# Layer 1 cross attention: score pieces of the first and third unit as 64-row products, side by side on the array

## The diff under test

The query operand of a unit holds zeros outside its heads' 32 partitions each. Unit 0 (rows of the first two heads) uses only partitions 0 to 63, unit 2 only 64 to 127; unit 1 uses both halves. The pieces of units 0 and 2 now contract over their 64 partitions alone. The order within a round changes from unit after unit to: unit 0, unit 2, unit 1 for one range of keys, then the same for the next range. In a step, two pieces are now issued behind its first transposed tile and the third behind its third tile, where there was one behind each of the first three. The banks go by the running number of the piece. No instruction is added or taken away.

```diff
+HALF1 = {0: (0, P // 2), FULL1 - 1: (P // 2, P)}
...
         def piece1(n):
-            return *ROWS1[n // NP], n % NP
+            r, u = ROWS1[n // NP]
+            if r is None:
+                return r, u, n % NP
+
+            m = n - NP * FIRST1[r]
+            return r, (0, FULL1 - 1, 1)[m % FULL1], m // FULL1
...
-            return min(PIECES1, AHEAD1 + NP * (t // STEP1) + min(NP, t % STEP1 + 1))
+            return min(PIECES1, AHEAD1 + NP * (t // STEP1) + (2 if t % STEP1 < STEP1 // 2 else NP))
...
-                    last = pe.matmul(ps[:, j, 0:k1 - k0], qf[:, r, u * P:(u + 1) * P], kst[:, r, k0:k1],
+                    p0, p1 = HALF1.get(u, (0, P))
+                    last = pe.matmul(ps[:, n % NP, 0:k1 - k0], qf[p0:p1, r, u * P:(u + 1) * P], kst[p0:p1, r, k0:k1],
                                      start=True, stop=True)
...
-                dve.tensor_reduce(negmin3[:, slot1(n), j:j + 1], ps[:, j, 0:k1 - k0], AX.X, ALU.max)\
+                dve.tensor_reduce(negmin3[:, slot1(n), j:j + 1], ps[:, n % NP, 0:k1 - k0], AX.X, ALU.max)\
```

More of the change, by code:

```diff
@@ L304, in piece1 @@
         def piece1(n):
-            return *ROWS1[n // NP], n % NP
+            r, u = ROWS1[n // NP]
[3 more added lines that the diff above has]
+            return r, (0, FULL1 - 1, 1)[m % FULL1], m // FULL1
         def slot1(n):
-            r, u = ROWS1[n // NP]
+            r, u, _ = piece1(n)
             return REST_SLOT if r is None else QUADS * (r % 2) + u
@@ L747, in s1_piece @@
                         pe.wait_ge(load[f"kst{q}"], 16 * 3 * QUADS)
-                elif r is not None and r > 0 and u == 0 and j == 0:
+                elif r is not None and r > 0 and n == NP * FIRST1[r]:
                     pe.wait_ge(b["q_p"], 4 + r)
@@ L752, in s1_piece @@
                     for q in range(ROUNDS):
-                        last = pe.matmul(ps[:, j, 0:k1 - k0], qrest[:, q, :], kst[:, q, k0:k1],
+                        last = pe.matmul(ps[:, n % NP, 0:k1 - k0], qrest[:, q, :], kst[:, q, k0:k1],
                                          start=q == 0, stop=q == ROUNDS - 1)
                 else:
-                    last = pe.matmul(ps[:, j, 0:k1 - k0], qf[:, r, u * P:(u + 1) * P], kst[:, r, k0:k1],
+                    p0, p1 = HALF1.get(u, (0, P))
+                    last = pe.matmul(ps[:, n % NP, 0:k1 - k0], qf[p0:p1, r, u * P:(u + 1) * P], kst[p0:p1, r, k0:k1],
                                      start=True, stop=True)
```

## The computation

```python
cq = heads(ci @ cq_w, NH, CHD)            # 16 heads of 8, 100 queries
ck, cv = jnp.split(encoder_outputs @ ckv_w, 2, axis=-1)   # 1444 keys
scores = einsum('bhqd,bhkd->bhqk', q * scale, k)
p = softmax(scores, axis=-1)
cctx = einsum('bhqk,bhkd->bhqd', p, v)    # then @ cdense_w
```

## The kernel as it stood

| | |
|---|---|
| median of three runs | 223.36 us |
| profiled execution | 224.05 us, span of the slowest core 222.3 us |
| PE busy | 208.2 us (94%) |
| DVE busy | 129.9 us (58%) |
| ACT busy | 124.9 us (56%) |
| granted TensorE clock, core 1 | 0.994 of full speed |

### Its profile

One profiled execution on the slowest core, in us unless ns is written; L12 is line 12 of the kernel. 1 busy time (PEld: TensorE's weight loads), 2 busy tenths in 40 slices (PEclk: granted clock), 3 DMA queues, 4 the chain that ended last, 5 costly groups with the idle time before them and its releaser, 6 DMA issues.

```text
span 222.3 us, 4232 instructions; the slowest of 8 cores (220.2 to 222.3 us)
## 1 busy us (share of the span) xinstructions
PE 208.2 (94%) x1623; PEld 169.5 (76%) x1623; DVE 129.9 (58%) x337; ACT 124.9 (56%) x277; POOL 30.8 (14%) x46
## 2 busy tenths in 40 slices
PE   7799899999999999999999999999999799999892
PEld 6797788879978978898996687567777557858491
DVE  0349986568669748314047829897881403255663
ACT  3357866727649955524454963067688543054943
POOL 3006910200000320075000005700000000000000
PEclk9999999999999999999999999999999999999997
DMA  5984999920000000012434432697000000000000
GB/s 94 271 255 117 377 338 318 271 85 0 0 3 0 0 0 3 0 46 37 70 62 67 70 60 45 212 310 242 3 0 4 3 0 0 4 0 0 0 3 18
DMA packets 9238, 18.82 MB, mean 85 GB/s; under 512 B 1946, under 2 KB 6530, under 8 KB 8706
## 3 DMA queue, kind: packets, MB, share of 16 engines
q1 hardware_dynamic: 9218, 18.55, 30.0%
HBM read 16.22 MB, written 0.10 MB: 73 GB/s over the span
## 4 chain that ended last, share of the span: by engine, by line
PE 70%; DVE 16%; ACT 5%; DMA 4%; issue 2%; SPq 0%; DVEq 0%; ACTq 0%
PE ps L536 11%; PE ps L511 7%; PE ps L520 7%; PE ps L442 6%; PE ps L790 5%; DVE negmin L1476 5%; PE ps L860 4%; DMA early<-in_wq 4%; PE ps L804 4%; DVE wide L1341 3%; PE ps L877 2%; PE ps L756 2%; PE ps L941 2%; PE ps L920 2%; PE ps L620 2%
## 5 line engine op out<-in xcount | busy, mean ns | idle before, releaser
L536 PE MATMUL ps<-pt,split 128*128 128x384 f32 (+5 forms) x144 | 36.0, 363 | 0.8 <-DVE pt L1362 0.8
L1074 ACT ACTIVATE pt<-ps 128x384 fp32r<-128x384 f32 (+5 forms) x48 | 23.6, 501 | 22.2 <-PE ps L520 22.2
L1362 DVE TENSOR_TENSOR pt<-ps,pt 128x384 fp32r<-128x384 f32 (+5 forms) x48 | 27.1, 569 | 11.8 <-ACT pt L1074 11.5
L511 PE MATMUL ps<-split,qr 128*128 128x512 f32 (+3 forms) x117 | 31.5, 398 | 0.3 <-DVE negmin L1341 0.3
L1181 ACT ACTIVATE wide<-ps 128x400 f32<-128x400 f32 (+1 forms) x48 | 20.8, 505 | 15.0 <-PE ps L790 15.0
L1341 DVE CUSTOM_DVE_ANT_0 wide<-ps,bias 128x512 f32<-128x512 f32 (+3 forms) x39 | 24.7, 654 | 5.3 <-PE ps L511 5.2
L536 PEld LDWEIGHTS ps<-pt,split 128*128 128x128 f32 (+1 forms) x144 | 24.0, 189 | 4.6 <-DVE pt L1362 2.4
L520 PE MATMUL ps<-ident,wide 128*128 128x128 f32 (+1 forms) x156 | 25.0, 273 | 0.6 <-ACT wide L1067 0.6
L1476 DVE TENSOR_REDUCE negmin<-ps 128x1 f32<-128x512 f32 (+1 forms) x39 | 23.2, 649 | 3.8 <-PE ps L756 3.3
L520 PEld LDWEIGHTS ps<-ident,wide 128*128 128x128 f32 (+1 forms) x156 | 19.3, 137 | 5.3 <-issue 1.4
L511 PEld LDWEIGHTS ps<-split,qr 128*128 128x128 f32 (+1 forms) x117 | 19.8, 185 | 3.1 <-issue 0.6
(11 more groups left out here) (236 smaller groups left out, 331.4 us busy)
## 6 DMA issues: line engine op xcount, KB each, us to landing
early<-in_gu SPq DMA_DIRECT2D x4, 688.0 KB, 9.0
early<-in_w SPq DMA_DIRECT2D x2, 1024.0 KB, 13.1
wqkv<-in_qkv SPq DMA_DIRECT2D x2, 768.0 KB, 16.3
split<-bias SPq DMA_DIRECT2D x32, 45.1 KB
early<-in_down SPq DMA_DIRECT2D x2, 640.0 KB, 11.1
early<-in_wq SPq DMA_DIRECT2D x1, 1024.0 KB, 8.6
early<-in_wo SPq DMA_DIRECT2D x1, 1024.0 KB, 9.9
wgate<-in_wgate SPq DMA_DIRECT2D x2, 512.0 KB, 11.1
```

Source lines behind the costliest of these rows:

```text
L511: last = pe.matmul(dst, w[:, col:col + m], v[:, k0:k1], start=i == 0, stop=i == 2)
L536: last = pe.matmul(ps[:, 6, 0:w], lh[0:kr, c, :], rh[0:kr, tt % RING, 0:w], start=c == 0 and i == 0, stop=c == CHUNKS - 1 and i == 2)
L1074: act.activation(pthi[0:kr, tt % RING, 0:w], ps[0:kr, 3 + tt % RING, 0:w], ACT.Copy).then_inc(a["pt_hi"], 1)
L1362: dve.tensor_tensor(ptlo[0:kr, tt % RING, 0:w], ps[0:kr, 3 + tt % RING, 0:w], pthi[0:kr, tt % RING, 0:w].bitcast(FP32), ALU.subtract).then ...
```

## Expected

It took DVE to pace round 0, steps 0 and 1 and the end of steps 2 and 5, PE steps 3, 4, 6 and 7. -0.67 + 0.24 + 0.05 = about -0.4 us gave 222.95 us, 8 in 10 between 222.4 and 223.5.

## Measured

Change in run time: +1.3%.

The kernel became slower: 226.44 us (median of 4 runs, 226.3 to 227.13) against 223.34 us (median of 4), a ratio of 1.0133 with a 95% interval of 1.0119 to 1.0147, or +3.0 us by the ratio. The profiled execution took 226.33 us, with a span of 224.5 us on the slowest core and a granted clock of 0.993 there, against 0.994 before; the clock isn't what changed. In three runs of the experiments, and in one of the kernel before beside them, some cores were granted a lower clock (0.86 to 0.95 over the run) and the time was above 240 us: the ratios leave these slow runs out.

The account below looks back on a forecast made before the run.

Parts of the forecast that it names:

- PE paces steps 3, 4, 6 and 7: In these four steps PE sets the pace; DVE waited 0.62 us for PE before its maxima in step 4.
- a pair hides one product there: Steps 3, 4, 6, 7: running both array halves at once saves 0.84 us in full, 0.67 counted (80%, for second weight loads).
- ahead of step 0 nothing is won: Before step 0, DVE's maxima follow without a pause and dummy products stand between the pieces: no gain.
- steps 2 and 5 hang on DVE: Their end waits for three DVE maxima (1.79 us) and the addition to the queries (0.46 us) before the next round's first tile.
- 0.12 us more for three 512-key maxima in each: Steps 2 and 5: three 512-key maxima replace two and one of 420, 0.12 us each, 0.24 us on the path.
- steps 0 and 1 are paced by DVE: Each piece waits for a maximum three before it; a pair's second product, before its bank is free, costs 0 to 0.1 us.
- a pair that doesn't overlap: Second product waits for weights or bank, leaving only longer DVE chains: 223.36 + 0.3 = 223.7 us; slower had chance 0.11.

## Review

### Why the prediction was wrong

Predicted were 222.95 us, between 222.4 and 223.5; 226.44 us was measured, a ratio of 1.0133 (1.0119 to 1.0147).

**The main cause: each change between 128-row and 64-row products costs PE 0.19 to 0.20 us, and the change put two of them around every pair and every single 64-row piece, which made the kernel slower.** With the same new order and all products over 128 rows the kernel took 224.11 us, ratio 1.001 (0.9977 to 1.0042). There two 512-key pieces in a row and the two transposed tiles behind them took 0.47 + 0.36 = 0.83 us of the chain; with 64 rows 0.43 + 0.56 = 0.99. With both products on the same half the pair took 0.66. So a pair pays 0.19 on entry and 0.20 on leaving and wins 0.23 by overlap: a loss of 0.16 us. In the traces the cost shows as weight loads that no longer run ahead: before, a load began 0.19 us ahead of its product (152.61 and 152.80 us); after, load and product begin together (154.07, 154.50 us). One load takes 0.19 us, as much as a change costs.

Point by point:

- *That PE paces steps 3, 4, 6 and 7 (a step is four transposed tiles with up to three pieces) and that a pair hides one product there, 0.84 us in full, 0.67 counted.* The overlap was right, and even complete: with both products on the same half of the array the pair took 0.23 us more for 512 keys and 0.18 for 420, and all steps together 1.0 us more. The sum failed because it had no term for the changes of kind, which take 0.39 us a pair back. It priced the second weight load inside the pair, though both loads together take 0.19 us, instead of the loads at its edges.
- *That ahead of step 0 nothing is won, because DVE's maxima follow without a pause.* No gain was right; that nothing would be lost either was the dearest error, 1.18 us. There the 64-row pieces stand alone between 128-row dummy products, so two of three pieces and their dummies take 0.43 + 0.42 us instead of 0.23 + 0.23. One range of keys needs 2 x 0.85 + 0.46 = 2.16 us of PE, while DVE's three maxima need 1.8 to 1.9: PE became the slower one. With the dummies behind 64-row pieces also in 64 rows, the stage (first piece to first transposed tile) fell from 11.0 to 9.8 us, and with round 0 over 128 rows too.
- *That steps 2 and 5 hang on DVE, with 0.12 us more for three 512-key maxima in each.* Right, and near in size: 1.89 us instead of 1.79. Missed was that their first maximum waits for PE: from the start of the pieces to the start of the maxima the chain took 0.26 us with 128 rows in the new order and 0.47 with 64 (159.31 to 159.78). A DVE-paced step is entered through PE, so it paid the entry too.
- *That steps 0 and 1 are paced by DVE and lose only 0 to 0.1 us, where a bank isn't free yet.* The bank cost more: with 128 rows in the new order the pair of step 0 took 0.65 us, its second product waiting for a maximum, against 0.47 for the pair of step 3. This 0.18 and the maxima's 0.10 make up the 0.29 us that order and places cost in steps 0 to 2; over all steps it was 0.3 to 0.4 (26.8 to 26.9 against 26.4 to 26.5 us, 128 rows in both). And with 64 rows PE paid the way back here too: the two tiles behind step 0's pair took 0.57 us instead of 0.37.
- *The way to the slower side was said to be a pair that doesn't overlap, 223.7 us.* That was the wrong mechanism: it does overlap. What it missed could have been read from the kernel before, at a change of the column count. A transposed tile takes 0.38 us of the chain right behind the products with the values, which fill 32 columns (128\*32), and 0.18 us behind a 128-column product. The weight loads also begin together with the products at such a change, at 156.49 and again at 157.31 us. The cost has the same size; that it is the same one is an inference, which no run tested. The sum had no place for it. Chain of waits and timeline of the kernel before, core 1:

```profile
155.60 0.18 PE ps L790
...
156.56 0.82 PE ps L804 x32
157.38 0.38 PE ps L790
```

```profile
156.49 0.67 PEld L804 LDWEIGHTS ps<-wide 128*32 128x32 f32 x32 [0.27 <-issue]
156.49 0.89 PE L804 MATMUL ps<-wide 128*32 128x100 f32 x32
157.31 0.19 PEld L790 LDWEIGHTS ps<-qr,split 128*128 128x128 f32 x1 [0.15 <-ACT wide L1181]
157.31 0.45 PE L790 MATMUL ps<-qr,split 128*128 128x400 f32 x1
```

The Trainium skill, TensorEngine Tiling (Array Packing), Tiling Modes, lists under Key Properties: "Mode switching requires drain". The traces agree that such a change costs time in both directions, 0.19 to 0.20 us; the drain itself they don't show. The Trainium skill, TensorE: Matmul & The Clock Gate, Part 3, says that products on different row groups start about 4 ns apart. The traces agree as far as their 0.01 us tell: the two 64-row products of a pair take 0.50 us together, and one alone takes 0.50 as well.

Where the 2.87 us of the profiled stages lie: 1.18 in the first stage and 1.69 in steps 0 to 8, of which 0.3 to 0.4 go to the order and the places (shown with 128 rows) and about 1.3 to the 64 rows, which is the changes of kind less what the overlap saves. With one piece behind each of three tiles, and so four changes in a step instead of two and no pair, the way from the first to the last tile grew from 28.1 to 28.2 us to 31.6 to 31.7. What makes a change of kind take 0.2 us inside the array, beyond the load that doesn't run ahead, no run here shows.

### What to carry to other kernels

Before products are packed on parts of the array, count how often the shape of the array changes in PE's order: one pair between full products pays two changes, 0.39 us here, to hide one product of 0.18 to 0.23 us. Longer runs of the same kind would have to share the two changes: two pairs in a row would hide 0.36 to 0.46 us for 0.39, an estimate from these figures that no run tested. Dummy products belong to the count. Where an idle-looking stage is paced by another engine, compare PE's new need with that engine's, instead of calling the change free.

### What was not expected of the hardware

What wasn't expected are the changes of kind above, and a granted clock that fell for a while. With one piece behind each of the first three tiles, core 1 was granted 0.50 of full speed, the 1.2 GHz level, from 148 to after 154 us, behind a stretch with PE busy for 2.43 of 3 us, while core 0 kept 1.00 with the same program. Stretches of core 1 (us; PE, PEld, DVE, ACT, POOL busy, clock, DMA share, GB/s):

```profile
145.00:148.00 3.00, 2.43 (x8) 1.18 (x8) 2.97 (x8) 1.01 (x2) 0.00 (x0) 0.97 0.96 286
148.00:149.00 1.00, 1.00 (x3) 0.90 (x4) 0.64 (x2) 0.50 (x1) 0.00 (x0) 0.50 1.03 302
```

Its first to last tile took 34.6 us (146.2 to 180.8) against 31.7 on core 0, and core 5 took 34.6 us too, granted 0.50 from 148 to 154 us as well. This execution took 232.97 us; one in which no core's span was above 228.3 us took 230.06.
